# Regrouping P*V into five runs per batch with four probability buffers, and one set of mask marks for both attention passes

## The edit

`probs` gets a fourth buffer, and the P*V tiles of a batch go in runs given by `PV_PLAN`: none in step 1, three tiles in steps 2 and 3, two in steps 4 and 5, and the last three in step 0 of the next batch. `FILL_PLAN` moves two fills into step 1, one from step 0 and one from step 2. The marks of the mask lie in three buffers that both passes read, and the copy of them on GpSimd (`marks2`) goes.

```diff
-FILL_PLAN = [(2, 2, 0, 2), (1, 2, 0, 3), (2, 1, 0, 1), (2, 0, 0, 3), (2, 1, 2, 0), (0, 0, 0, 0)]
+FILL_PLAN = [(1, 2, 0, 2), (2, 3, 0, 3), (2, 0, 0, 1), (2, 0, 0, 3), (2, 1, 2, 0), (0, 0, 0, 0)]
+PV_PLAN = [(), (), (0, 1, 2), (3, 4, 5), (6, 7), (8, 9)]
...
-        probs = sb("probs", [P, 3, 1024])
+        probs = sb("probs", [P, 4, 1024])
...
-        a1 = [sb(f"mark_pass1_{i}", [P, SK], BF16) for i in range(2)]
-        a2 = [sb(f"mark_pass2_{i}", [SQ, SK], BF16) for i in range(2)]
+        marks3 = [sb(f"marks_{i}", [P, SK], BF16) for i in range(3)]
...
             def marks(b):
 
-                if b >= 2:
-                    pool.wait_ge(unit_done, FILLS * (b - 1))
+                if b >= 3:
+                    pool.wait_ge(unit_done, FILLS * (b - 2))
+                    await_filled(pool, ("tile", b - 3, NT - 1))
                 pool.wait_ge(mask_landed, 32 * (b + 1))
-                pool.tensor_scalar(a1[b % 2][:, :], mraw[:, :], 0, MARK, ALU.is_le, ALU.mult).then_inc(mark_ready, 1)
-
-            def marks2(b):
-
-                if b >= 2:
-                    await_filled(pool, ("tile", b - 2, NT - 1))
-                pool.wait_ge(mark_ready, b + 1)
-                pool.tensor_copy(a2[b % 2][:, :], a1[b % 2][0:SQ, :]).then_inc(mark2_ready, 1)
+                pool.tensor_scalar(marks3[b % 3][:, :], mraw[:, :], 0, MARK, ALU.is_le, ALU.mult).then_inc(mark_ready, 1)
...
                 await_filled(act, use)
-                if n >= 3:
-                    act.wait_ge(pv_done, n - 2)
-                nc.scalar.activation(probs[0:r, n % 3, :], bank(use)[0:r, :], ACT.Exp).then_inc(read_of(use), 1)
+                if n >= 4:
+                    act.wait_ge(pv_done, n - 3)
+                nc.scalar.activation(probs[0:r, n % 4, :], bank(use)[0:r, :], ACT.Exp).then_inc(read_of(use), 1)
...
             for b in range(B):
                 pe.wait_ge(negmax_copied, b + 1)
-                pe.wait_ge(mark2_ready, b + 1)
+                pe.wait_ge(mark_ready, b + 1)
...
                     scores(b, 2 * i, masked)
                     next_fills(first)
                     if i == 0 and b > 0:
-                        pv(b - 1, NT - 2)
-                        pv(b - 1, NT - 1)
-                    if i > 0:
-                        pv(b, 2 * i - 2)
-                    if 0 < i < 5:
-                        pv(b, 2 * i - 1)
+                        for t in range(NT - 3, NT):
+                            pv(b - 1, t)
+                    for t in PV_PLAN[i]:
+                        pv(b, t)
                     if i == 5 and b + 1 < B:
                         max_rows(b + 1)
                     next_fills(second)
...
                     if i == 5:
                         scores(b, NT - 1, masked)
-                        pv(b, NT - 4)
-                        pv(b, NT - 3)
                     step(b, i)
                     next_fills(fourth)
...
-            pv(B - 1, NT - 2)
-            pv(B - 1, NT - 1)
+            for t in range(NT - 3, NT):
+                pv(B - 1, t)
```

More of the change, by code:

```diff
@@ L175, in cross_attention @@
         mark_ready = sem("mark_ready")
-        mark2_ready = sem("mark2_ready")
         q1_ready = sem("q1_ready")
@@ L390, in _ @@
             spread(q1[0], 0, q1_ready)
-            marks2(0)
             spread(q2[0], 0, q2_ready)
@@ L396, in _ @@
             spread(q2[1], 1, q2_ready)
-            marks2(1)
             pool.wait_ge(q2_ready, 2)
-            pool.wait_ge(mark2_ready, 2)
             pool.wait_ge(negmax_copied, 1)
@@ L411, in _ @@
                 spread(q2[b % 2], b + 2, q2_ready)
-                marks2(b + 2)
             pool.wait_ge(negmax_copied, B)
@@ L484, in exp @@
                 await_filled(act, use)
-                if n >= 3:
-                    act.wait_ge(pv_done, n - 2)
-                nc.scalar.activation(probs[0:r, n % 3, :], bank(use)[0:r, :], ACT.Exp).then_inc(read_of(use), 1)
+                if n >= 4:
+                    act.wait_ge(pv_done, n - 3)
+                nc.scalar.activation(probs[0:r, n % 4, :], bank(use)[0:r, :], ACT.Exp).then_inc(read_of(use), 1)
             def mark_sum(b):
                 act.wait_ge(mark_ready, b + 1)
-                nc.scalar.activation(ajunk[:, :], a1[b % 2][:, :], ACT.Identity, accum_out=asum[:, b % 2:b % 2 + 1]).then_inc(marksum_ready, 1)
+                nc.scalar.activation(ajunk[:, :], marks3[b % 3][:, :], ACT.Identity, accum_out=asum[:, b % 2:b % 2 + 1]).then_inc(marksum_ready, 1)
             def query_hi(part):
@@ L679, in mark_scores @@
                     for n in range(2):
-                        nc.tensor.matmul(s2[0:r, 512 * n:512 * n + 512], a2[b % 2][:, P * t:P * t + r],
+                        nc.tensor.matmul(s2[0:r, 512 * n:512 * n + 512], marks3[b % 3][0:SQ, P * t:P * t + r],
                                          mrhs[:, f, :, :].rearrange("p h q -> p (h q)"), start=False, stop=True, skip_group_check=True)
@@ L702, in pv @@
                     last = nc.tensor.matmul(po[32 * c:32 * c + 32, P * half:P * half + P], vx[0:r, b % 2, t, 32 * j:32 * j + 32],
-                                            probs[0:r, (NT * b + t) % 3, P * j:P * j + P], start=(t == 0 and half == 0), stop=(t == NT - 1), skip_group_check=True)
+                                            probs[0:r, (NT * b + t) % 4, P * j:P * j + P], start=(t == 0 and half == 0), stop=(t == NT - 1), skip_group_check=True)
                 last.then_inc(pv_done, 1)
@@ L898, in unit @@
                     op = nc.vector.tensor_tensor_reduce(out=sjunk[:, n % 3, at:at + w], in0=s1[n % 3][:, at:at + w],
-                                                        in1=a1[b % 2][:, 512 * c:512 * c + w], scale=1.0, scalar=-3.0e38, op0=ALU.add, op1=ALU.max,
+                                                        in1=marks3[b % 3][:, 512 * c:512 * c + w], scale=1.0, scalar=-3.0e38, op0=ALU.add, op1=ALU.max,
                                                         accum_out=mx[:, b % 2, j, c:c + 1])
@@ L970, in _ @@
             dve.wait_ge(mask_landed, 32)
-            nc.vector.tensor_scalar(a1[0][:, :], mraw[:, :], 0, MARK, ALU.is_le, ALU.mult).then_inc(mark_ready, 1)
+            nc.vector.tensor_scalar(marks3[0][:, :], mraw[:, :], 0, MARK, ALU.is_le, ALU.mult).then_inc(mark_ready, 1)
             token_stats(1, range(1, NTT))
```

## What the kernel has to compute

```python
q, k, v = heads(layernorm(x), Wq, bq), heads(ctx, Wk, bk), heads(ctx, Wv, bv)   # 16 heads of 8
scores = jnp.einsum('bhqd,bhkd->bhqk', q, k) / jnp.sqrt(8.)
scores = jnp.where(mask[:, None] > 0, scores, -10000.0)                          # (16, 16, 64, 1601)
attn = jax.nn.softmax(scores, axis=-1)
x = x + jnp.einsum('bhqk,bhkd->bhqd', attn, v).transpose(0, 2, 1, 3).reshape(16, 64, 128) @ Wo + bo
```

## The kernel as it stood

| what | value |
|---|---|
| time, median of 3 runs | 694.76 us (693.8 to 699.2) |
| the profiled execution: its own time / its span | 695.93 us / 693.9 us |
| TensorE matmul (PE) busy | 644.2 us, 93% |
| VectorE (DVE) busy | 402.3 us, 58% |
| ScalarE (ACT) busy | 409.7 us, 59% |
| GpSimd (POOL) busy | 234.6 us, 34% |
| L669, second-pass scores on PE | 140.4 us busy |
| L702, P*V on PE | 115.2 us busy |
| L653, fills on PE | 163.8 us busy |
| L487, exponential of one tile on ACT | 212.3 us busy, 1023 ns each |

### Its profile

One profiled execution on the slowest core, in us unless ns is written; L12 is line 12 of the kernel. 1 busy time (PEld: TensorE's weight loads), 2 busy tenths in 40 slices (PEclk: granted clock), 3 DMA queues, 4 the chain that ended last, 5 costly groups with the idle time before them and its releaser, 6 DMA issues. The chain is left out here.

```text
span 693.9 us, 17212 instructions
## 1 busy us (share of the span) xinstructions
PE 644.2 (93%) x6566; PEld 502.8 (72%) x6566; DVE 402.3 (58%) x1498; ACT 409.7 (59%) x568; POOL 234.6 (34%) x209
## 2 busy tenths in 40 slices
PE   7889899999999999999999999999997888999997
PEld 4556677776777777677777767777665576889997
DVE  6575576757567675756767575576815674411212
ACT  3557666575766657576665757666564865353350
POOL 6356525333352533335253333542052240011110
PEclk9899999999999999999999999999999999999999
DMA  7966455656645564764555566535502000010111
GB/s 163 226 134 148 112 130 136 156 139 143 150 113 129 136 146 113 176 152 108 134 136 143 146 141 148 117 88 132 151 7 64 1 1 16 16 46 31 34 41 31
DMA packets 61539, 75.21 MB, mean 108 GB/s; under 512 B 9448, under 2 KB 45536, under 8 KB 61440
## 3 DMA queue, kind: packets, MB, share of 16 engines
q1 hardware_dynamic: 59074, 72.09, 43.5%
q10 hardware_dynamic: 2366, 1.71, 1.1%
HBM read 33.59 MB, written 0.52 MB: 49 GB/s over the span
## 5 line engine op out<-in xcount | busy, mean ns | idle before, releaser
L898 DVE CUSTOM_DVE_ANT_0 masked_scores_junk<-scores_rows,mark_pass 128x512 bf16<-128x512 f32 (+1 forms) x512 | 266.9, 572 | 152.0 <-PE scores_rows L653 150.4
L487 ACT ACTIVATE probs<-wide 128x1024 f32<-128x1024 f32 (+1 forms) x208 | 212.3, 1023 | 147.5 <-PE wide L669 145.0
L653 PE MATMUL scores_rows<-key_stack,q_pass 96*128 96x512 f32 (+1 forms) x512 | 163.8, 406 | 4.7 <-DVE chunk_max L898 2.7
L669 PE MATMUL wide<-q_pass,key_stack 98*128 98x256 f32 (+1 forms) x832 | 140.4, 294 | 18.7 <-DVE keys_lo L879 14.4
L669 PEld LDWEIGHTS wide<-q_pass,key_stack 98*128 98x128 f32 (+1 forms) x832 | 115.7, 185 | 48.7 <-issue 43.6
L375 POOL TENSOR_SCALAR mark_pass<-mask_raw 128x1601 bf16<-128x1601 int32 x15 | 84.3, 5621 | 185.0 <-DMA mask_raw<-in_mask_BxSxS_if 146.0
L702 PE MATMUL out_acc<-probs,values 128*32 128x128 f32 (+1 forms) x3328 | 115.2, 276 | 0.7 <-issue 0.3
L366 POOL TENSOR_TENSOR q_pass<-q_roles,constants 96x256 fp32r<-96x256 f32 x128 | 75.2, 616 | 91.3 <-PE wide L669 85.0
L702 PEld LDWEIGHTS out_acc<-probs,values 128*32 128x32 f32 (+1 forms) x3328 | 84.1, 109 | 29.7 <-issue 25.5
L653 PEld LDWEIGHTS scores_rows<-key_stack,q_pass 96*128 96x128 f32 x512 | 80.6, 191 | 32.1 <-DVE chunk_max L898 18.3
L1597 ACT ACTIVATE hidden<-moe_bank,b_cols 128x512 f32<-128x512 f32 x64 | 41.3, 689 | 49.9 <-PE moe_bank L1645 48.7
(11 more groups left out here) (222 smaller groups left out, 589.6 us busy)
## 6 DMA issues: line engine op xcount, KB each, us to landing
key_stack<-keys_hi SPq DMA_DIRECT2D x120, 128.0 KB, 2.4
mask_raw<-in_mask_BxSxS_if SPq DMA_DIRECT2D x32, 400.2 KB, 6.3
key_stack<-keys_hi SPq DMA_DIRECT2D x124, 72.1 KB, 2.1
context<-in_ctx SPq DMA_DIRECT2D x15, 512.0 KB, 4.6
key_stack<-keys_lo SPq DMA_DIRECT2D x60, 128.0 KB, 2.4
key_stack<-keys_lo SPq DMA_DIRECT2D x64, 72.1 KB, 2.1
w<-in_L_ffn_w SPq DMA_DIRECT2D x16, 256.0 KB, 3.0
context<-in_ctx SPq DMA_DIRECT2D x15, 256.0 KB
```

The lines of the kernel that those rows point to most:

```text
L487: nc.scalar.activation(probs[0:r, n % 3, :], bank(use)[0:r, :], ACT.Exp).then_inc(read_of(use), 1)
L653: last = nc.tensor.matmul(s1[n % 3][:, w * i:w * i + w], q1[b % 2][0:KS, P * j:P * j + P], kst[b % 2][0:KS, j // 2, 512 * c:512 * c + w], ...
L669: last = nc.tensor.matmul(s2[0:r, 256 * g:256 * g + 256], kst[b % 2][p0:p1, g, P * t:P * t + r], q2[b % 2][p0:p1, 256 * g:256 * g + 256], ...
L898: op = nc.vector.tensor_tensor_reduce(out=sjunk[:, n % 3, at:at + w], in0=s1[n % 3][:, at:at + w], in1=a1[b % 2][:, 512 * c:512 * c + w], ...
```

## Forecast, written ahead of the run

The prediction took TensorE, busy 93% of the span, to bound the sixteen attention batches. Its terms, -7 + 0 - 4 + 12, came to about +1 us: no change, 696 us, range 685 to 706.

## On the chip

Slower: a run takes 1.5% more time than it did.

The changed kernel takes 705.75 us (705.13 to 707.52, 4 runs) against 694.28 us (693.27 to 699.2, 4 runs): ratio 1.0151, 95% interval 1.0106 to 1.0196. It is 1.5% slower, and the profiled spans say the same (705.4 us against 693.9 us, +11.5 us).

The account below looks back on a forecast made before the run.

Parts of the forecast that it names:

- The wait for the low key halves ahead of tile 7: TensorE before tile 7: one more P*V tile ahead makes this wait nearly vanish, 14 x 0.5 = 7 us gained.
- Ahead of tile 11: Low-key-halves wait vanishes, but about 0.5 us a batch returns as the value projection's wait on ScalarE: nothing gained.
- Seven runs of P*V tiles that stand back to back become five: P*V on TensorE: entering a run costs at most 0.2 us, so 2 x 16 fewer runs save 3 to 6 us.
- Five fills in a row: Second step, no P*V between: fourth and fifth fill wait for VectorE, about 0.8 us in 15 batches, 12 us lost.
- The prediction's 0.66 us for VectorE's part: Row-max fills: VectorE needs 577 + 83 ns for each, so five need 3.3 us against 1.6 us on TensorE.
- The prediction's way to slower: VectorE's second-step backlog lasts into the third, delaying low key halves; 7 us not won, 12 stay: about 704 us; slower 0.25.

## Afterwards

### Why the prediction missed the size: the stall at five fills was counted, the gains against it were put too high

The change made the kernel 1.5% slower (694.28 to 705.75 us). The prediction gave 696 us, no change, with 706 us as the upper end. It had nearly all the mechanisms, but it summed them to +1 us where +11.5 us came. That 705.75 us still lies below its upper end is owed to the width of the range and not to the sum.

**The main cause of the slowdown.** The second step of a batch now has five row-max fills between two tiles and no P*V among them. TensorE makes a fill in 0.28 us, VectorE takes one in 0.61 us, and three banks lie between. The five took 2.36 us in place of 1.40. With the fills of the changed kernel dealt to the steps as before, the time was 696.7 us. With the kernel before and only its fills dealt in the new way, two P*V tiles part the five into two and three; they took 1.40 us and the kernel 697.1 us. So neither half costs by itself: a batch takes 30.42 us before, 30.35 and 30.48 with either half, and 31.09 with both. With VectorE's part of a fill cut to half its columns, the five took 1.61 us and a batch of the changed kernel 29.95 us.

This stall was in the prediction's sum, at about its size. What failed is what it set against the stall. The terms of the sum, each as 14 or 15 batches of what was measured from start to start:

- The wait for the low key halves ahead of tile 7 nearly vanishes, -7 us. The third P*V tile there rode almost free: tile 6 to tile 7 went from 2.58 to 2.66 us with 0.44 us more work. That is 0.36 us a batch, about -5 us. Right in mechanism, 2 us too large.
- Ahead of tile 11 the same wait vanishes, but about 0.5 us comes back as a wait of the value projection, behind tile 12, for the exponential: 0. This term missed by most. The gain came: tile 11 starts 2.22 us behind tile 10 with two P*V tiles between them, and 2.23 with one, so 0.45 us was won. But more came back. The projection starts 1.85 us behind tile 11, and tiles 11 and 12 fill only 1.14 of them: 0.71 us, all covered by the two P*V tiles that stood there. The net is a loss of 0.26 us a batch, +3.6 us. With tile 9 alone put back behind tile 12 the projection started at 1.85 us again, tile 11 at 2.23, and the batch took 31.08 us, so tile 9 costs the same in either place, as the prediction had it. It was tile 10 that it did not count. Behind tile 9 this tile had moved the projection only from 1.85 to 2.15 us, 0.30 us; in the next step, where it now stands, it costs its full 0.44 us. The other 0.12 us is about what tiles 8 and 9 save by standing in one run, and that time goes into the wait.
- Seven runs of P*V tiles that stand back to back become five, -3 to -6 us. By the starts of the rows a run of one takes 0.57 us, of two 1.01, of three 1.45. Six pairs and a single make 6.63 us, three triples and two pairs 6.37: 0.26 us a batch, -3.9 us. Right as work on TensorE; the part that the wait took back is in the term above.
- Five fills in a row, +12 us, some of it lost before. From tile 2 to tile 3, with two P*V tiles less and two fills more, 2.00 us should have been enough; it took 2.88. That is 0.88 us a batch, +13 us, and all of it new: the stall of about 0.4 us ahead of the next P*V run, which was there before, stayed. The prediction's 0.66 us for VectorE's part was a little long: it added the 83 ns of the read that follows each fill to a mean over long and short fills, but VectorE starts the next long fill in the same moment as that read, 0.61 us after the start of the one before. Tile 6 also starts 0.10 us later behind tile 5, in both kernels with the new deal of fills, +1.5 us; the prediction has no term for it, and its cause was not tried.

These come to about +9 us. Counted by batches, the second to the fourteenth lose 0.67 us each, 8.7 us, and the ends give the rest: the first batch starts 2.1 us earlier but takes 1.6 us more, the last batch with fills 2.7 us more and the last of all 0.7 us more. In the last batch with fills two waits of 1.5 us stand. One is for the row maxima's DMA, and it was 0.51 us before, when the run of P*V tiles 9 and 10 stood ahead of it: the same cover again. For the other the profile names no releaser; why it came was not tried.

The prediction's way to slower, VectorE's backlog delaying the low key halves, came to about 704 us. That this number is near is chance, for it did not come that way: the wait for the low key halves fell from 14.4 to 0.7 us.

The Trainium skill, Perfetto Trace Analysis, section "Optimization Strategy", reads the same gap repeated on the engine that should be saturated as a possible sign of too few buffers. This case agrees in kind: the repeated gap is at the three banks of row-max scores. More banks were not tried; with the same three the five fills lost nothing, 1.40 us, when two P*V tiles parted them.

### What to carry to other kernels

When two engines share a few buffers, spread the work of the faster one out, with other work between it. Check a new order over its longest unbroken run against the slower engine's time per buffer, here 0.61 us against 0.28, rather than over the batch's averages. When a piece of work moves away from a wait, count the cover that it gave where it stood, for every piece that moves: tile 10 cost 0.30 us where it partly filled a gap, and 0.44 us elsewhere. And read waits of TensorE on its weight loads and on start-to-start times, since the modelled ends cover most of a wait.

### What the runs showed of the hardware

TensorE's granted clock fell in the last batch of some runs, in which there are no fills and TensorE often waits. In the changed kernel with VectorE's row maxima cut to half the columns it was at 0.50 from 500 to 510 us, which is the lower of the two levels, 1.2 GHz, after a wait of 1.5 us, and a run of three P*V tiles took 2.79 us in place of 1.52. The changed kernel had the same wait of 1.5 us at the same place and kept 1.00 there. The Trainium skill, TensorE: Matmul & The Clock Gate, section "What's actually happening", says that the clock follows how busy TensorE has lately been. The fall in a thin stretch agrees with that; why one run falls and another does not is left open. In the runs with the old deal of fills and with the shortened maxima the stretch from the last batch's first tile to the next stage took 3 and 6 us longer than in the changed kernel, as much as the experiments differ in time, so they were compared by the length of a batch.
